# Handing the second chunk's turned z to the first feed-forward layer, and moving its statistics

### Which function is being tuned?

```python
x = x + mamba(_layernorm(x), ...)
x = x + ffn(_layernorm(x), ...)
x = x + attention(_layernorm(x), ...)
x = x + ffn(_layernorm(x), ...)

def ffn(hidden_states, W_q, keys, down_embed, up_embed, gate_w, up_w, down_w):
    queries = (hidden_states @ W_q).reshape(2, n, RETRIEVAL // 2)
    routing = jnp.einsum('tnd,tdk->tnk', queries, keys)
    scores2, idx2 = jax.lax.top_k(routing, TOP_K)
    ...
    scores, pk = jax.lax.top_k(all_scores, TOP_K)
    indices = jnp.take_along_axis(all_idx, pk, axis=-1)
    de, ue = down_embed[indices], up_embed[indices]
    ew = jax.nn.silu(jnp.einsum('nh,nkh->nk', x, de)) * jax.nn.softmax(scores, axis=-1)
    experts_states = jnp.einsum('nk,nkh->nh', ew, ue)
    return jax.nn.silu(x @ gate_w) * (x @ up_w) @ down_w + experts_states
```

### What was edited?

Mamba's tail, which turns the normalised chunk 1 for its queries, copies it a second time into `shared.z_second`. The first FFN takes z of chunk 1 from there, split in the midst of chunk 0, with no `turn_z(1)` and no DMAs for it; chunk 1's tokens so lie in the order of tiles and not of quadrants. In the first FFN `statistics(2)` goes from behind block 8 to the layer's beginning and `statistics(6)` from behind block 10 to block 5; in the second FFN the statistics of chunk 6 go to the beginning and those of chunk 7 stay behind block 8. GpSimd's two powers stand ahead of the scores of chunk 1.

```diff
                     if ASKED[k] == 0:
                         last = nc.scalar.activation(shared.zs[:, 0, d, :], bank(name, k), ACT.Copy)
+                    elif ASKED[k] == 1:
+                        last = nc.scalar.activation(shared.z_second[:, d, :], bank(name, k), ACT.Copy)
...
+        self.z_second = self.turned[:, 2 * CHUNK:(2 + KD) * CHUNK].rearrange("p (k t) -> p k t", k=KD)
...
+    IN_TILES = 2 if first else 1
...
+        def whole_z(c):
+            return shared.z_second if c < IN_TILES else z_raw[:, :, :]
...
-                if c < LAST:
-                    sp.wait_ge(turned_z_ready, c + 1)
+                if IN_TILES - 1 <= c < LAST:
+                    sp.wait_ge(turned_z_ready, c + 2 - IN_TILES)
                     to_quadrants(z_raw, turned_z[:, :], KD, z_landed)
...
                 low(3, (2, 3))
+                inverse(2, 1)
+                inverse(6, 2)
             for c in range(1, CHUNKS):
                 scores(c)
-                if c == 1 and first:
-                    inverse(2, 1)
-                elif c == 1:
+                if c == 1 and not first:
...
                 weights(c)
-                if first and c == 1:
-                    inverse(6, 2)
...
             def high_z(c):
-                act.wait_ge(z_landed, ALL_QUADS * c)
-                nc.scalar.activation(zs[c % 2][0], z_raw[:, :, :], ACT.Copy).then_inc(zhi_ready, 1)
+                need(act, z_landed, ALL_QUADS * (c + 1 - IN_TILES))
+                nc.scalar.activation(zs[c % 2][0], whole_z(c), ACT.Copy).then_inc(zhi_ready, 1)
...
-                    if i == 6 and 0 < c < LAST:
+                    if i == 6 and c < LAST and (c > 0 or first):
                         high_z(c + 1)
...
-                if c == 0:
+                if c == 0 and not first:
                     high_z(1)
...
-                    if c > 0:
+                    if c >= IN_TILES:
                         to, u, s = by_tile(to), quadrants(u), quadrants(s)
...
             def late_statistics():
-                for k in (LAST - 1, LAST):
-                    own.link(token_statistics(nc, own, norms, res, stats, mv4, pause, k))
+                own.link(token_statistics(nc, own, norms, res, stats, mv4, pause, LAST))
...
                 if i == 5:
-                    turn_z(1)
-                if i == 8:
                     if first:
-                        statistics(2)
+                        statistics(6)
                     else:
-                        late_statistics()
-                if i == 10 and first:
-                    statistics(6)
+                        turn_z(1)
+                if i == 8 and not first:
+                    late_statistics()
...
-                    if i == 7 and c > 0:
+                    if i == 7 and (c > 0 or first):
                         low_z(c + 1)
...
-                if c == 0:
+                if c == 0 and not first:
                     low_z(1)
...
             nc.vector.memset(mhalf[:, :], -0.5)
+            if first:
+                statistics(2)
+            else:
+                own.link(token_statistics(nc, own, norms, res, stats, mv4, pause, LAST - 1))
```

More of the change, by code:

```diff
@@ L1517, in low_z @@
                 dve.wait_ge(zhi_ready, c)
-                nc.vector.tensor_tensor(zs[c % 2][1], z_raw[:, :, :], zs[c % 2][0].bitcast(FP32),
+                nc.vector.tensor_tensor(zs[c % 2][1], whole_z(c), zs[c % 2][0].bitcast(FP32),
                                         ALU.subtract).then_inc(z_ready, 1)
```

### What did one profiled run look like?

One profiled execution on the slowest core, in us unless ns is written; L12 is line 12 of the kernel. 1 busy time (PEld: TensorE's weight loads), 2 busy tenths in 40 slices (PEclk: granted clock), 3 DMA queues, 4 the chain that ended last, 5 costly groups with the idle time before them and its releaser, 6 DMA issues. The chain is left out here.

```text
span 1824.7 us, 26545 instructions
## 1 busy us (share of the span) xinstructions
PE 1702.6 (93%) x9321; PEld 1342.0 (74%) x9321; DVE 1488.4 (82%) x2336; ACT 1073.0 (59%) x1870; POOL 1093.0 (60%) x705
## 2 busy tenths in 40 slices
PE   8889999899998989867999999999999999999999
PEld 3556666566666666655778888888889788888888
DVE  6899999999999999999897767776356786666664
ACT  7786887878787786787533444443444444444442
POOL 3899999999999999999932222220554322222220
PEclk9998999999999999988999999999999999999999
DMA  6323332333333333244011111121000021111121
GB/s 212 95 90 98 105 99 98 100 105 94 100 98 97 106 95 104 91 160 136 1 39 32 36 35 35 36 59 24 7 0 0 1 52 43 46 47 36 47 50 44
DMA packets 113934, 125.63 MB, mean 69 GB/s; under 512 B 18832, under 2 KB 66064, under 8 KB 113680
## 3 DMA queue, kind: packets, MB, share of 16 engines
q1 hardware_dynamic: 113808, 124.03, 23.3%
HBM read 95.14 MB, written 4.72 MB: 55 GB/s over the span
## 5 line engine op out<-in xcount | busy, mean ns | idle before, releaser
L388 POOL TENSOR_TENSOR m_U<-m_U,m_C 128x1024 f32<-128x1024 f32 x255 | 600.5, 2367 | 23.4 <-DVE m_U L950 13.2
L530 PEld LDWEIGHTS m_y<-ident,m_U 128*128 128x128 f32 x2048 | 250.9, 148 | 122.4 <-issue 69.0
L530 PE MATMUL m_y<-ident,m_U 128*128 128x128 f32 x2048 | 283.4, 285 | 33.6 <-POOL m_U L388 33.4
L950 DVE TENSOR_TENSOR_SCAN m_U<-m_dA,m_carry,m_U 128x512 f32<-128x512 f32 x256 | 311.1, 1263 | 2.8 <-ACT m_dA L780 2.4
L950 DVE TENSOR_TENSOR_SCAN m_U<-m_dA,m_U 128x512 f32<-128x512 f32 x256 | 296.3, 1203 | 12.7 <-ACT m_dA L780 6.5
L780 ACT ACTIVATE m_dA<-high,m_negA 128x512 f32<-128x512 f32 x256 | 172.8, 685 | 70.3 <-DVE m_U L950 69.9
L780 ACT ACTIVATE m_dA<-even,m_negA 128x512 f32<-128x512 f32 x256 | 171.2, 684 | 59.7 <-DVE m_U L950 57.1
L1241 POOL TENSOR_TENSOR SW<-g_Rt 128x512 f32<-128x512 f32 x32 | 40.9, 1309 | 255.6 <-DMA g_CT<-SW 235.9
L1241 POOL TENSOR_TENSOR SW<-f_Rt 128x512 f32<-128x512 f32 x32 | 40.2, 1287 | 216.7 <-DMA f_CT<-SW 216.7
L511 PE MATMUL m_psB<-m_stack,m_pick 128*128 128x512 f32 x196 | 100.9, 515 | 45.5 <-DVE m_U L933 44.2
L933 DVE TENSOR_TENSOR m_U<-even,m_psB 128x1024 f32<-128x1024 f32 x99 | 118.1, 1193 | 3.0 <-PE m_psB L511 3.0
(11 more groups left out here) (409 smaller groups left out, 4418.2 us busy)
## 6 DMA issues: line engine op xcount, KB each, us to landing
m_C<-bc_rows SPq DMA_DIRECT2D x256, 256.0 KB, 3.2
m_B<-bc_rows SPq DMA_DIRECT2D x60, 256.0 KB, 3.6
f_CT<-SW SPq DMA_DIRECT2D x128, 64.0 KB, 2.1
g_CT<-SW SPq DMA_DIRECT2D x128, 64.0 KB, 2.1
even<-in_ffn_w SPq DMA_DIRECT2D x16, 256.0 KB, 5.2
f_z_raw<-f_turned_z SPq DMA_DIRECT2D x112, 32.0 KB, 1.9
g_z_raw<-g_turned_z SPq DMA_DIRECT2D x112, 32.0 KB, 1.9
out<-res SPq DMA_DIRECT2D x7, 512.0 KB, 2.8
```

The costliest lines, as they stand in the source:

```text
L388: pool.tensor_tensor(u, u, C[:, M % C_RING, :].unsqueeze(1).to_broadcast([P, PE_E, CHUNK]), ALU.mult).then_inc(hc_ready, 1)
L530: last = nc.tensor.matmul(y[:, t, j * P:(j + 1) * P], U[:, M % U_RING, j, t * P:(t + 1) * P], ident[:, :], start=False, stop=n == N - 1, i ...
L950: nc.vector.tensor_tensor_scan(u, dA[:, s % A_RING, :], u, carry[:, e, n:n + 1] if q else 0.0, ALU.mult, ALU.add).then_inc(scan_done, 1)
```

### How long did it take before?

| | |
|---|---|
| median of 3 runs | 1828.08 us (1828.0 to 1828.47) |
| profiled execution | 1826.42 us, span 1824.7 us |
| granted TensorE clock, mean | 0.978 |
| PE busy | 1702.6 us, 93% |
| DVE busy | 1488.4 us, 82% |
| ACT busy | 1073.0 us, 59% |
| POOL busy | 1093.0 us, 60% |

### Faster or slower?

The edit hardly moved the run time (-0.38%).

The kernel after takes 1820.41 us (median of 6 runs, 1819.4 to 1821.92) where the kernel before took 1827.84 us beside it (6 runs, 1826.22 to 1828.47): ratio 0.9962, 95% interval 0.9949 to 0.9975, so 4.6 to 9.3 us less. (The quotient of the two medians is 0.9959.) The profiled executions, 1821.76 us after and 1826.42 us before, differ by 4.7 us only: the one after lies near the slowest of its set, the one before near the fastest.

The account below looks back on a forecast made before the run. TensorE was taken to set the time in both feed-forward layers except chunk 0, where VectorE is full. Gains of 2.45 + 1.4 + 1.0 + about 0.2 = 5.1 us, from 1828.1, gave 1823.0 us (range 1820.6 to 1825.6).

Parts of the forecast that it names:

- one of the two blocks of statistics: First FFN, chunk 0: of the statistics behind products 8 and 10, one leaves VectorE; the other goes to the layer's start.
- The wait of 1.38 us ahead of block 5's output: First FFN, chunk 0, at 926.43 us: goes but comes back at once, as product 8's coefficients land no sooner; net zero.
- The wait of 2.45 us behind the statistics: First FFN, chunk 0, at 942.51 us: goes, as both blocks of statistics ahead of it do; 2.45 us gained.
- The spell at the lower clock: First FFN, behind the wait at 942.51 us: should go with it; at most 1.65 us, counted as 1.4.
- The second FFN's wait of 1.03 us behind the statistics: Second FFN: one block of statistics (1.40 us plus some 0.5) leaves the stretch ahead; the wait goes, for 1.0 us.
- The statistics at the layer's start: First FFN's start, where VectorE stood 2.98 us anyway; feared, with other delays, to outweigh the waits won: about 1829 us.
- The two copies added to ScalarE in Mamba: Mamba: taken to be free, as ScalarE waits for VectorE there; feared to delay the scan, part of the 1829 us case.
- small waits: Last term of the summed gain, with no place given: about 0.2 us.

### Why was the prediction right in place and short in size?

The prediction was 1823.0 us (1820.6 to 1825.6), a gain of 5.1 us. The median, 1820.41 us, is 0.2 us below that range; the ratio to the kernel before, 0.9962, on its 1828.08 us makes 1821.1 us, inside it. Between the medians the gain is 7.4 us, and the interval of the ratio makes it 4.6 to 9.3. Direction and place were right, the size was low.

**The main cause** is that no statistics are left on VectorE behind blocks 8 and 10 of chunk 0; the block behind 10 weighs most. With the statistics moved and nothing else (one block then stays behind block 8) the kernel goes from 1827.61 to 1822.91 us (ratio 0.9974, 0.9964 to 0.9983). The hand-over of chunk 1's z alone, which takes 5.7 us of work from VectorE in the same chunk, brings nothing (0.9998, 0.9988 to 1.0007). With one block of statistics put back behind block 10 the changed kernel took 1823.20 us, and its chunk 0 3.55 us more. So the prediction had its gain from the right part of the change, but it said that one of the two blocks of statistics would leave VectorE. None does: chunk 2's stands at the layer's start, chunk 6's behind block 5, where the hand-over makes room for it.

**The wait of 1.38 us ahead of block 5's output would come back at once: right.** It went, and TensorE waited 1.60 us for block 7's low half, queued behind a product that waits for the coefficients' DMA. Up to the output of the last four blocks chunk 0 took 43.32 us before and 43.49 after, so the step was worth nothing, as predicted. With the hand-over alone VectorE stood 2.47 us ahead of that product. In all seven profiles the product began 37.1 to 37.7 us behind the chunk's first matmul. This is why work taken from a full engine bought nothing here: it was taken ahead of a landing that did not move. With block 7's low half put ahead of the product the 1.60 us wait vanished and the chunk was 0.97 us shorter, but the second FFN's chunk 0 was 0.27 longer and the kernel, at 1820.68 us, no faster.

**The wait of 2.45 us behind the statistics would go: right.** It is gone without them and was 1.99 us with one block back.

**The spell at the lower clock would go with it (1.4 us): it did.** In the three kernels with that wait - the one before, the hand-over alone, and the one with a block put back - the clock averaged 0.89 from 935 to 950 us; in the four without it - the kernel after, the statistics moved alone, block 7's low half put first, the powers put back - it was 1.00. Behind Mamba none of the seven profiles shows another spell. At the lower of the two levels (1.2 GHz for 2.4) output matmuls started 213 ns apart for 117 ns: 16 of them cost some 1.5 us. The Trainium skill, "TensorE: Matmul & The Clock Gate", section "What's actually happening", has the gate set by how busy TensorE has been recently, and says that it has only these two levels; in this stretch the traces agree with both. The clock was not changed by itself in any run, so the link from wait to clock rests on these seven profiles.

**The second FFN's wait of 1.03 us behind the statistics would go, for 1.0 us: right.** It went, and its chunk 0 was 1.24 us shorter.

**The statistics at the layer's start would cost nothing: right in the first FFN.** They pushed the first product by 0.62 us, and TensorE's wait for an output there stayed at 0.9 us.

**The missed size.** The terms of the first FFN came to 4.05 us (2.45 of wait, 1.4 of clock, 0.2 of small waits) and its chunk 0 gave 4.90. From the start of the last four blocks' output to the end of the chunk the kernel before took 10.67 us and the one after 5.60, which is 48 matmuls back to back. So 5.07 us went there. The waits of 0.47 and 2.45 us and 1.5 us of clock make 4.4 of them: the 0.2 us for small waits was short by the 0.47 us wait, which I had not counted in full. Most of what is left lies around the waits. The shorter one, listed at 0.47 us, put starts 0.75 and 0.23 us apart that are 0.12 us apart elsewhere, and so cost 0.74.

**What the hand-over adds** once the statistics are out of the way is not shown by itself. Chunk 0 is 1.07 us shorter in the kernel after than with the statistics moved alone (50.16 to 49.09), but the two differ also in where chunk 6's statistics stand, behind block 5 or 8. The 0.3 us wait for the low half of z, which came by DMA, is gone. The kernels' times don't part them: the intervals of the two ratios, 0.9949 to 0.9975 and 0.9964 to 0.9983, overlap.

**What stays open.** The two chunks 0 account for 6.14 us of gain, chunks 1 to 6 lost 0.7 us in the profiled pair, and Mamba was 1.06 us longer in it. The prediction took the two copies added to ScalarE in Mamba to be free, and that was right within 0.1 us: from ScalarE's row ahead of them to the first FFN it is 71.65 us in the kernel before and 71.66 to 71.75 in four profiles with them. (Two more profiles, one without and one with the copies, took 72.96 and 73.11 us there; their clock averaged 0.89 from 818 to 893 us, for 0.93 in the kernel before and the one after.) Of the 1.06 us 0.96 had been lost before the first copy, in an execution whose clock averaged 0.95 over the first 300 us, where it was 0.97 in the kernel before. Timed runs of the kernel after spread from 1819.4 to 1821.9 us, and their mean clock goes with it: 0.979 or 0.980 up to 1820.5 us, 0.977 in the two at 1821.8 and 1821.9. Runs of the kernel before don't keep to that order (1825.5 us at 0.976, 1828.3 at 0.979). The 1.3 us between 6.14 and the median's 7.4 lie inside its interval and I have no row for them.

### What carries over to other kernels?

On a full in-order engine, the place of a block of work can matter more than its length: look for the semaphore that another engine or a DMA sets at a fixed time, and count only the work behind that point. Here 5.8 us of small statistics behind it cost more than 5.7 us of normalising and turning ahead of it. When a wait is taken away, look for what stands next in line; here it was a landing of coefficients, then the landing of z.

### What did the runs show of the hardware?

- In chunk 0 of the first FFN waits of TensorE of 1.99 to 2.45 us were followed, within 2 us of their end, by some 3 us at the lower clock, in three profiles of three: about 1.5 us more than the wait itself. In the other four profiles the longest wait in that chunk was 0.94 to 1.67 us and no spell followed. Nor did one follow a wait of 1.82 us in the second FFN of the kernel with a block put back, where the clock stayed at 1.00.
- The low spells of Mamba differ between executions with the same program: five profiles of the changed Mamba ended it at 892.87 to 894.04 us, two of the old one at 891.86 and 892.98.
- VectorE's normalising of four tiles took 4.30 us in the kernel before while GpSimd split weights beside it (GpSimd's row began at 917.69 and ran 5.59 us), and 1.38 us for four tiles at 943.00 in the kernel with the powers put back, where GpSimd's last row had ended (it began at 941.95 and ran 1.01 us). That GpSimd's work is the reason wasn't tested.
